# Six more pairs of attention row maxima joined by ScalarE, four more rows ahead of the first burst, and two small maxima operations moved from VectorE to GpSimd

### Which function is being tuned?

```
def _L1_attn_ref(x, Wq, bq, Wl, bl, Wk, bk, Wv, bv, Wo, bo):
    q = (x @ Wq + bq).reshape(B, S, H, Dh)          # H = 16 heads, Dh = 16, S = 1024
    latent = x @ Wl + bl
    k = (latent @ Wk + bk).reshape(B, S, H, Dh)
    v = (latent @ Wv + bv).reshape(B, S, H, Dh)
    scores = jnp.einsum('bihd,bjhd->bhij', q, k) * SCALE
    attn = jax.nn.softmax(scores, axis=-1)
    out = jnp.einsum('bhij,bjhd->bihd', attn, v).reshape(B, S, D)
    return out @ Wo + bo
```

### Which lines change?

Joined pairs now also cover the first 12 tiles of the second unit (10 pairs become 16), with their differences in the column banks. The maxima of the first unit are transposed between the two parts of this stretch. 46 row tiles instead of 42 are made ahead of burst 0, and the 4 rows behind its column tiles are gone. The first unit's maxima are loaded by SyncE alone (ScalarE issued half). From the second unit on, DVE only writes `head_max`, and POOL makes the two fp16 parts in three small operations.

```diff
-AHEAD = MAX_TILES + 10
-CATCH_UP = 1
+AHEAD = MAX_TILES + 14
-JOINED = tuple(range(2 * FIRST_ROWS, MAX_TILES, 4))
+JOINED = tuple(range(2 * FIRST_ROWS, AHEAD - 2, 4))
...
-            if n in DIFFERENCE and n < MAX_TILES:
-                b = COL_BANK[DIFFERENCE[n] % len(COL_BANK)]
+            if n in DIFFERENCE:
+
+                banks = COL_BANK if n < MAX_TILES + 4 else COL_BANK[1:]
+                b = banks[DIFFERENCE[n] % len(banks)]
...
             sp.wait_ge(mT_done, 1)
-            load_maxima(sp, 0, [1])
+            load_maxima(sp, 0)
...
+            def maxima_in_parts(u):
+
+                pool.wait_ge(max_step, u + 1)
+                pool.tensor_scalar(scaled_max[:], head_max[:], -1.0 / MAX_UNIT, 1.0, ALU.mult, ALU.mult)\
+                    .then_inc(m_scaled, 1)
+                pool.wait_ge(m_scaled, u)
+                pool.wait_ge(mT_full, u)
+                pool.tensor_copy(m16[:, :, :, 0], scaled_max[:]).then_inc(m16_hi_done, 1)
+                pool.wait_ge(m16_hi_done, u + 1)
+                pool.tensor_tensor(m16[:, :, :, 1], scaled_max[:], m16[:, :, :, 0], ALU.subtract)\
+                    .then_inc(m16_done, 1)
...
-            for n in range(MAX_TILES):
-                if n in DIFFERENCE:
-                    excess_of(n)
-            maxima_to_rows(0)
-            act.wait_ge(mT_done, 1)
-            load_maxima(act, 0, [0])
+            for n in sorted(DIFFERENCE):
+                if n == MAX_TILES + 4:
+                    maxima_to_rows(0)
+                excess_of(n)
...
-            for n in range(2 * FIRST_ROWS, MAX_TILES, 4):
+            for n in JOINED:
+                if n == MAX_TILES + 4:
+                    pe.wait_ge(excess_done, DIFFERENCES_AHEAD_OF_MAXIMA)
+                    maxima(0)
                 for part in range(2):
                     for k in range(2):
                         difference(n + k, part)
                 for k in range(2, 4):
                     row_tile(n + k)
-            for n in range(MAX_TILES, AHEAD):
+            for n in range(JOINED[-1] + 4, AHEAD):
                 row_tile(n)
-                if n == MAX_TILES + 3:
-                    pe.wait_ge(excess_done, LEAD_DIFFERENCES)
-                    maxima(0)
             pe.wait_ge(v_ones_done, 1)
+            pe.wait_ge(excess_done, len(DIFFERENCE))
...
-                if n < CATCH_UP:
-                    for _ in range(GH):
-                        row_tile(row)
-                        row += 1
...
             def unit_maxima(u):
 
                 dve.wait_ge(rows_max_done, reduced_by(MAX_TILES * (u + 1) - 1))
+                if u >= 2:
+                    dve.wait_ge(m16_done, u)
+                dve.tensor_reduce(head_max[:], row_max[:, u % 2], AX_X, ALU.max).then_inc(max_step, 1)
                 if u:
-                    dve.wait_ge(mT_full, u)
-                dve.tensor_reduce(head_max[:], row_max[:, u % 2], AX_X, ALU.max).then_inc(max_step, 1)
-                dve.wait_ge(max_step, 2 * u + 1)
+                    return
+                dve.wait_ge(max_step, 1)
                 dve.tensor_scalar(m16[:, :, :, 0], head_max[:], -1.0 / MAX_UNIT, None, ALU.mult)\
-                   .then_inc(max_step, 1)
-                dve.wait_ge(max_step, 2 * u + 2)
+                   .then_inc(m16_hi_done, 1)
+                dve.wait_ge(m16_hi_done, 1)
```

More of the change, by code:

```diff
@@ L64 @@
 MAX_TILES = (TT // IB) * GH * IB
-AHEAD = MAX_TILES + 10
-CATCH_UP = 1
+AHEAD = MAX_TILES + 14
 FIRST_ROWS = 6
-JOINED = tuple(range(2 * FIRST_ROWS, MAX_TILES, 4))
+JOINED = tuple(range(2 * FIRST_ROWS, AHEAD - 2, 4))
 DIFFERENCE = {q + k: 2 * j + k for j, q in enumerate(JOINED) for k in range(2)}
 SUM_OF = {q + 2 + k: 2 * j + k for j, q in enumerate(JOINED) for k in range(2)}
-LEAD_DIFFERENCES = sum(n < MAX_TILES for n in DIFFERENCE)
+DIFFERENCES_AHEAD_OF_MAXIMA = DIFFERENCE[MAX_TILES + 1] + 1
 LEAST = -3.4028234e38
@@ L198, in build @@
         head_max = sb("head_max", [P, TT // IB, GH])
+        scaled_max = sb("scaled_max", [P, TT // IB, GH])
         m16 = sb("m16", [P, TT // IB, GH, 2], F16)
@@ L347, in build @@
         max_step = signal("max_step")
+        m_scaled = signal("m_scaled")
+        m16_hi_done = signal("m16_hi_done")
         m16_done = signal("m16_done")
@@ L493, in load_group, with load_maxima @@
                        .then_inc(loaded or (q_loaded if which == "q" else k_loaded)[g], 16)
-        def load_maxima(eng, u, halves=range(2)):
+        def load_maxima(eng, u):
             g, ib = divmod(u, IB)
-            for half in halves:
+            for half in range(2):
                 at = HALF * half + SPLIT_ROWS
@@ L850, in _ @@
             negate_keys(0)
-            for e in range(2, EXPERTS):
-                down_weights(split_d[e])
+            for u in range(1, UNITS):
+                maxima_in_parts(u)
+                if u + 1 < EXPERTS:
+                    down_weights(split_d[u + 1])
             for k in range(UNITS - 1):
@@ L1741, in row_max_of @@
                 if n % MAX_TILES == 0 and u >= 2:
-                    dve.wait_ge(m16_done, u - 1)
+                    dve.wait_ge(max_step, u - 1)
                 dve.tensor_reduce(row_max[:, u % 2, it, hh, jb:jb + 1], bank[row_bank[n]][:], AX_X, ALU.max)\
```

### What did one profiled run look like?

How to read it: one execution, slowest core, us unless ns; L and a number is a source line. 1 busy time by engine, 2 the same in 40 slices (tenths; PEclk the granted TensorE clock), 3 DMA queues, 4 the chain that set the end, 5 groups by cost and what they waited for, 6 DMA issues and landing times.

```text
span 478.9 us, 6987 instructions; the slowest of 8 cores (474.3 to 478.9 us)
## 1 busy us (share of the span) xinstructions
PE 426.1 (89%) x2598; PEld 202.3 (42%) x2598; DVE 337.9 (71%) x677; ACT 266.6 (56%) x470; POOL 160.7 (34%) x166
## 2 busy tenths in 40 slices
PE   1699889999659889988989889898899999999997
PEld 1348636657334321212222122123265666566656
DVE  5844564845777899999999999976564864344435
ACT  1574246275263455888888888897735322321240
POOL 2997815993325300011010110154123323322240
PEclk9988868888557765999999999999999999999999
DMA  7992000000101133100000000000000000000002
GB/s 211 304 268 59 0 1 1 1 0 1 44 0 32 35 78 95 52 1 23 1 25 25 1 25 0 25 3 1 1 0 1 1 0 1 3 0 1 0 1 88
DMA packets 16595, 16.92 MB, mean 35 GB/s; under 512 B 2865, under 2 KB 15026, under 8 KB 16562
## 3 DMA queue, kind: packets, MB, share of 16 engines
q1 hardware_dynamic: 16406, 16.38, 12.4%
q10 hardware_dynamic: 156, 0.11, 0.1%
HBM read 12.16 MB, written 1.05 MB: 28 GB/s over the span
## 4 chain that ended last, share of the span: by engine, by line
PE 56%; DVE 32%; ACT 5%; issue 3%; DMA 1%; POOL 1%; SPq 1%; DVEq 0%; ACTq 0%; POOLq 0%
PE bank L1110 38%; DVE row_max L1743 24%; PE bank L1214 4%; ACT r L1054 3%; PE bank L1381 3%; PE bank L1124 2%; PE bank L1293 2%; PE bank L1369 2%; DVE r L1650 2%; PE bank L1391 2%; DVE r L1529 1%; PE bank L1168 1%; DVE xT L1549 1%; PE bank L1192 1%; PE bank L1156 1%
## 5 line engine op out<-in xcount | busy, mean ns | idle before, releaser
L1743 DVE TENSOR_REDUCE row_max<-bank 128x1 f32<-128x512 f32 x236 | 142.7, 682 | 2.5 <-PE bank L1293 2.5
L1054 ACT ACTIVATE r<-bank 128x512 f32<-128x512 f32 x256 | 131.2, 599 | 23.0 <-PE bank L1369 22.8
L1293 PE MATMUL bank<-k_stack,q_stack 64*128 64x512 f16 x256 | 84.6, 414 | 3.9 <-issue 1.4
L1369 PE MATMUL bank<-q_stack,k_stack 64*128 64x512 f16 x256 | 76.3, 393 | 12.5 <-ACT r L1054 8.1
L1381 PE MATMUL bank<-r 128*32 128x512 f32 x512 | 69.2, 613 | 2.0 <-ACT r L1054 0.9
L864 POOL TENSOR_TENSOR r<-r 128x512 f16<-128x512 f32 x32 | 37.5, 1172 | 75.7 <-ACT r L1072 74.2
L1065 ACT ACTIVATE r<-bank 128x512 f32<-128x512 f32 x32 | 19.0, 597 | 76.0 <-PE bank L1110 76.0
L1369 PEld LDWEIGHTS bank<-q_stack,k_stack 64*128 64x128 f16 x256 | 18.3, 94 | 87.8 <-ACT r L1054 73.4
L1812 DVE TENSOR_TENSOR r<-r,bank 128x512 f32<-128x512 f32 x32 | 22.0, 686 | 46.3 <-PE bank L1110 45.1
L1110 PE MATMUL bank<-xT,wg_hi 128*128 128x512 f16 x128 | 43.3, 379 | 0.0
L1110 PE MATMUL bank<-xT,wu_hi 128*128 128x512 f16 x128 | 43.3, 379 | 0.0
(11 more groups left out here) (234 smaller groups left out, 707.4 us busy)
## 6 DMA issues: line engine op xcount, KB each, us to landing
k_stack<-in_L_ffn_Wg_dram SPq DMA_DIRECT2D x1, 2048.0 KB, 10.8
q_stack<-in_L_ffn_Wu_dram SPq DMA_DIRECT2D x1, 2048.0 KB, 20.3
q_stack<-r SPq DMA_DIRECT2D x18, 64.0 KB, 2.3
k_stack<-r SPq DMA_DIRECT2D x18, 64.0 KB, 2.2
x_tok<-in_L_attn_x_dram SPq DMA_DIRECT2D x4, 256.0 KB, 4.3
wd_hi<-in_L_attn_w_dram SPq DMA_DIRECT2D x1, 1024.0 KB, 9.8
wd_lo<-in_L_attn_w_dram SPq DMA_DIRECT2D x1, 1024.0 KB, 12.9
r<-in_L_ffn_Wd_dram SPq DMA_DIRECT2D x4, 256.0 KB, 2.7
```

The lines of the kernel that those rows point to most:

```text
L1054: act.activation(probs[:, tile % P_SLOTS, :], col_bank((exp_done, tile + 1))[:], ACT.Exp, scale=SCALE).then_inc(exp_done, 1)
L1293: return pe.matmul(bank[row_bank[n]][:], qs[rows, g, hh % PH, it * P:(it + 1) * P], keys[rows, hh % PH], start=first, stop=last)
L1369: pe.matmul(col_bank((exp_done, tile + 1))[:], ks[rows, g, hh % PH, jt * P:(jt + 1) * P], qs[rows, g, hh % PH, ib * NB:(ib + 1) * NB], sta ...
L1743: dve.tensor_reduce(row_max[:, u % 2, it, hh, jb:jb + 1], bank[row_bank[n]][:], AX_X, ALU.max)\
```

### What were the times without the change?

| | before |
|---|---|
| median of 3 executions | 482.43 us (481.93 to 482.69) |
| the profiled execution's own time | 480.63 us |
| its span on the slowest core (core 2) | 478.9 us |
| busy share of the span: PE / DVE / ACT / POOL | 89% / 71% / 56% / 34% |
| plain row maxima (L1743, DVE) | 236 of them, 142.7 us busy |
| exponentials (L1054, ACT) | 256 of them, 131.2 us busy |
| share of the chain of waits: PE / DVE / ACT | 56% / 32% / 5% |
| of it DVE row maxima, L1743 | 24% |

### Faster or slower?

Run time went down by 0.61%.

The changed kernel took 479.36 us (median of 12 executions) against 482.45 us for the kernel before, measured beside it (12 executions). The ratio is 0.9939 with a 95% interval of 0.9921 to 0.9957: 2.9 us less, between 2.1 and 3.8 us. The medians lie 3.1 us apart. Executions in which one die ran at a lower clock and was over 1% longer (one of 497.29 us here, and others of 503 to 522 us in the experiments) are in none of the ratios.

What follows compares the result with a forecast made beforehand. DVE's row maxima (2.41 us a burst) and the TensorE-ScalarE loop (2.39 us) were taken as close limits. 482.4 - 2.1 (unit ends) - 1.1 (lead and first bursts) = 479.2 us, with 476.3 to 481.4 holding it 8 times in 10.

Steps and rivals of the forecast that it cites:

- the two terms of the sum: Whole kernel: 2.1 us gained at unit ends and 1.1 us net in lead and first bursts, taken from 482.4 us.
- The unit ends: At each unit's end DVE is free 0.43 us sooner; 0.35 us counted, six times, 2.1 us.
- Once in eight bursts: Interleaved bursts: once in eight, DVE ends the wait for the fourth column tile, 0.20 us later (0.45 against 0.25).
- Burst 0 was expected some 2 us later: Lead: six half-speed matmuls a quad instead of four, at clock 0.50, move burst 0 from 179.21 to near 181.3.
- The four extra rows gone from burst 0: Burst 0: its four extra rows go, 2.4 us of the 4.79 us up to 184.00.
- The net of 1.1 us for lead and first bursts: Lead and first bursts: later burst 0, four rows gone and no row backlog in burst 1 net 1.1 us gained.
- The rest of the 3.6 us: Joined pairs take 3.6 us off DVE in the lead; the loop holds 2.39 us, so the rest isn't paid out.
- POOL's operations late but in time: Unit ends: POOL's three operations finish later than DVE's two, but have over two microseconds before their transposes.
- the tail only shifted: After burst 53: the tail only shifts.
- The way to the other side: Lead: low clock and later table load cost 5 us instead of 2, giving 483.5 us; slower by over 0.2%: 0.08.

Runs made afterwards that it cites:

- GpSimd's parts alone: Kernel before, with only the fp16 parts of the maxima made by GpSimd from the second unit on; ratio 0.9978 (0.9949 to 1.0008).
- the first comparison: Whole changed kernel against the kernel before on the first chip, 12 executions each; 479.36 against 482.45 us, ratio 0.9939.
- the comparison on the third chip: Whole change again, against the kernel before and beside the lead alone; ratio to before 0.9898 (0.9860 to 0.9936).

### Why the prediction came out right, and where its steps missed

The time forecast was 479.2 us, and 479.36 us was measured; direction and total were right, but the two terms of the sum were not, and it is luck that their errors cancelled. The main cause of the gain is that the row maxima which VectorE has to take before the first `values` matmul got fewer: from the first unit's maxima to that matmul the kernel took 11.96 us before and 10.08 us after on most cores. The same change without the six new pairs, but with the four rows moved ahead, took 11.97 us; with four of the six pairs and the rows left in burst 0 it took 10.7 us. With the lead of the change alone (new pairs and moved rows, the fp16 parts by VectorE), the whole kernel took 0.9958 of the time before (0.9934 to 0.9983); a first, shorter measurement had given 0.9987 (0.9963 to 1.0011). The lesser cause is VectorE's shorter unit end: with GpSimd's parts alone the burst of 2.57 us became 2.39 us in each of six units, 1.1 us in the trace; in time that is inside the noise (0.9978, 0.9949 to 1.0008).

Point by point:

- **Two terms of the sum were mis-sized, and the errors cancelled.** The prediction put 2.1 us on the unit ends and 1.1 us on lead and first bursts. The traces show 1.0 to 1.1 us (6 x 0.18, less 0.06) and 1.9 us. That the total of 3.2 us came so near the measured 2.9 us is luck.
- **The unit ends: 0.43 us of VectorE's time freed, 0.35 us of it counted.** VectorE was freed by 0.42 us (the next row maximum starts 0.10 us behind `head_max`, 0.52 us before), but a unit got shorter by 0.17 us. With 19.87 us before, VectorE alone would need about 19.87 - 0.42 = 19.45 us a unit; the loop of TensorE and ScalarE needs 19.70 us, and that is the new period. The step that missed was to guess the loop's own extra at a unit boundary instead of adding it up: it is the transposes and the copy of the maxima (a burst of 2.74 us instead of 2.39 us) and ScalarE's copy of the unit's output (2.59 us): 6 x 2.39 + 2.74 + 2.59 = 19.67 us, beside 19.70 us measured.
- **Once in eight bursts VectorE was said to end the wait for the fourth column tile, 0.20 us later.** This reading was wrong. The profile of the kernel before named the row maximum as the last releaser (0.45 us of wait against 0.25), but the burst keeps its 2.59 us and the tile its wait of 0.45 us when VectorE is free. In the changed kernel, the timelines of ScalarE and TensorE on core 2 show what does it:

```profile
205.11 2.07 ACT L1070 ACTIVATE r<-bank 128x512 f32<-128x512 f32 x4 [0.33 <-PE bank L1385]
207.21 0.60 ACT L1052 ACTIVATE r<-bank 128x512 f32<-128x512 f32 x1
207.71 2.06 ACT L1070 ACTIVATE r<-bank 128x512 f32<-128x512 f32 x4
208.35 0.39 PE L1385 MATMUL bank<-q_stack,k_stack 64*128 64x512 f16 x1 [0.45 <-ACT r L1070]
```

  The copy of the unit's output (L1052) stands ahead of the next burst's exponentials, which start at 207.71 us, 2.60 us behind 205.11 us; the chain of waits of the changed kernel runs through exactly this exponential. The kernel before has the same three operations at 204.32, 206.42 and 206.92 us. Two engines were late by the same amount, and the profile could name only one.
- **Burst 0 was expected some 2 us later, because a joined quad has six matmuls at half speed instead of four.** It was 0.4 us later (5.03 against 4.66 us behind the first unit's maxima). Four things had been missed. The first new quad is issued ahead of those maxima. The matmuls of a pair use different halves of the array's rows (64 each, by the kernel's shapes) and start in twos: the six of the second quad take 1.1 us together (176.59 to 177.71 us on core 4), where six of 0.43 us one after another would be 2.6 us. The lower clock is felt in full only in the third quad, whose matmuls start 0.4 us apart (178.62, 179.02) where those of the second start 0.27 us apart (176.59, 176.86). And the DMA of the maxima holds burst 0 back to 4.6 us anyway, which showed when four pairs were joined and the rows left in burst 0. The windows of core 4 in the changed kernel (busy us and instructions of PE, PEld, DVE, ACT and POOL, then the granted clock, DMA share, GB/s):

```profile
176.00:177.00 1.00, 0.76 (x8) 0.47 (x10) 1.00 (x4) 0.30 (x1) 0.00 (x0) 0.81 0.17 41
178.00:180.00 2.00, 1.87 (x8) 0.55 (x8) 1.31 (x4) 1.15 (x3) 0.00 (x0) 0.50 0.03 8
180.00:184.00 4.00, 4.00 (x15) 1.07 (x13) 3.94 (x9) 3.97 (x7) 0.00 (x0) 0.50 0.43 105
```

  So the granted clock was 0.81 when the second quad started and 0.50, its lower level (1.2 GHz), when the third did. Bursts 0 and 1 then run at that level, as they did before.
- **The four extra rows gone from burst 0, 2.4 us.** The stretch from first column tile to first `values` fell by 2.25 us, as forecast. But the reason given for the gain was half wrong: with the rows moved ahead and no new pairs, the same shortening was paid back in full before burst 0. Moving rows is worth nothing where VectorE sets the pace on both sides; removing row maxima is.
- **The net of 1.1 us for lead and first bursts was not added up.** 2.4 us less and 2 us more leave 0.4 us; the other 0.7 us was put on burst 1, which would no longer drag a row backlog. The traces show no such gain: from the first `values` to those of burst 8 it took 20.4 to 21.4 us before and 20.6 to 21.2 us after, on six cores each; the means are 0.14 us apart, no more than the 0.18 us of the unit's end.
- **The rest of the 3.6 us that the pairs take off VectorE would not be paid out.** Right in kind: 1.9 us came out of 3.6. The trace of the changed kernel names most of the difference, VectorE's two waits of 0.78 and 0.63 us for late pairs.
- **POOL's operations late but in time, the tail only shifted:** both held. POOL's last part is ready 1.8 us before its transposes (the prediction had said over two), and from last `values` to the end both kernels take 136.3 us on core 2.
- **The way to the other side** (the new quads wholly at the lower clock, the table load behind the last positive part, the lead 5 us instead of 2) did not come up: only the third quad ran wholly at the lower clock. Its 483.5 us also does not follow from its terms: 3 us more than 479.2 us are 482.2 us. The table load for the exponentials did move to just before them, and held the first one until 181.72 us, inside a stretch that VectorE paced.

### What carries over to other kernels?

When a chain of waits shows one engine for a hundred microseconds, add up the period of the next limit (here 19.70 us against 19.87 us) before pricing relief: the gain is the difference of the two periods, not the work removed. A releaser named by the profile is only the last one; check whether a second engine was late by the same amount, as ScalarE's output copy was here. And where the same engine sets the pace before and after a point, moving work across that point gains nothing, while taking it off that engine does.

### What did the runs show of the hardware?

In the first comparison two cores of each profiled execution ran bursts 1 to 17 at 2.68 us instead of 2.39 us (2.83 instead of 2.59, 3.02 instead of 2.74). They were cores that had come early to the bursts: cores 4 and 5 before (first column tile at 174.6 and 174.0 us; the others of that die 175.7 and 174.3, the first die 179 us), cores 0 and 1 after (175.2 and 174.6 us). Windows of core 0 in the changed kernel, columns as above:

```profile
196.00:216.00 20.00, 18.68 (x126) 3.93 (x122) 18.10 (x31) 15.66 (x31) 2.39 (x5) 0.81 0.05 14
236.00:256.00 20.00, 17.74 (x140) 4.20 (x135) 19.82 (x35) 17.68 (x35) 2.39 (x5) 1.00 0.05 16
```

The granted clock was 0.81, which is neither of its two levels (0.50, 1.2 GHz, and 1.00, 2.4 GHz), and became 1.00 between 229 and 234 us. It is no mixture of the two: 196 to 216, 216 to 226 and 226 to 229 us all show 0.81. Other cores of that chip show the same 0.81 ahead of the bursts (core 4 from 176 to 177 us). It cost 4.9 us: 159.6 us from first to last `values` on core 0 against 154.7 us, the median of the six others, so that a core which came 5 us early lost nearly all of it. Cores 6 and 7 of the kernel before came as early and didn't have it; their mean clock was 0.95 and their spans 474 to 475 us. Nor had any core in the profiled executions on the two other chips, with first column tiles from 173 us on. What decides it is open; both kernels had it on two cores, so it is not part of the difference explained above.

Where the clock was low did weigh on the comparison on the third chip, in which the whole change gained 4.9 us instead of 2.9. In 7 of the 17 executions of the kernel before, two cores had a mean granted clock of 0.90 to 0.91 where the others had 0.94 to 0.96, and one of these two was the slowest of the eight each time; this was so in none of the six executions of the changed kernel and in one of twelve with the lead alone. Without those seven the median before is 479.9 us and not 480.6 us, which would explain 0.7 us of the surplus.
